# A decoder block on eight cores: the last states in pairs with three gated ones, the mask comparison kept through DRAM, and the feed-forward weights on GpSimd's queue

## The diff under test

The states form eight groups of two. The last three states, 13 to 15, and not two, get a gated C; their rows of C are loaded early and multiplied by the gate on GpSimd before the first state. VectorE's scans inside the stage come at every seventh pair up to state 12; scans and products of states 13, 14 and 15 follow the last weighted pair. The output weights, the residual rows and the query weights move to the third buffer of decays, so they load when its last pair is transposed; keys 0 and 1 load later, keys 2 after the first row maxima, keys 3 into the space of the context. Queries of group 0 are read back before groups 2 and 3 are stored. The comparison of the mask is written as bf16, stored in DRAM and read back; before, GpSimd read the mask again and compared it again. The feed-forward weights are loaded by GpSimd's queue, once keys 3 are there.

```diff
-SINGLE = 4
-GROUPS = tuple(tuple(range(n, n + GWIDE)) for n in range(0, NS - SINGLE, GWIDE))
-GROUPS += tuple((n,) for n in range(NS - SINGLE, NS))
+GROUPS = tuple(tuple(range(n, n + GWIDE)) for n in range(0, NS, GWIDE))
...
-        any_zero, ones = sb("any_zero", [P, 1]), sb("ones_col", [P, 1])
-        mask_in, zeros = (nc.alloc_sbuf_tensor_at(n, [P, LT, S2], t, offset=MASK_FIRST_AT)
-                          for n, t in (("mask_first", I32), ("mask_zeros", F32)))
+        any_zero, ones = sb("any_zero", [P, 1], BF16), sb("ones_col", [P, 1], BF16)
+        mask_in = nc.alloc_sbuf_tensor_at("mask_first", [P, LT, S2], I32, offset=MASK_FIRST_AT)
+        zeros = nc.alloc_sbuf_tensor_at("mask_zeros", [P, LT, S2], BF16, offset=ZEROS_FIRST_AT)
...
                 sp.dma_start(scratch["bcd"], xdbc[R:NX, 0:CH]).then_inc(bc_st, 16)
+                sp.wait_ge(s["mask_step"], 1)
+                sp.dma_start(scratch["zeros"].rearrange("t p n -> p t n"), zeros[:]).then_inc(bc_st, 16)
...
-    "Kg0": E_AT + 2 * ESLOT, "Kg1": E_AT, "Kg2": E_AT + ESLOT, "Kg3": DUT_AT,
+    "Kg0": E_AT, "Kg1": E_AT + ESLOT, "Kg2": DUT_AT, "Kg3": CTX_AT,
+    "w_out": E_AT + 2 * ESLOT, "wq": E_AT + 2 * ESLOT + 4096, "x_res": E_AT + 2 * ESLOT + 6144,
...
-        LAST = (NS - 2, NS - 1)
+LAST = (NS - 3, NS - 2, NS - 1)
...
-        SCANS_AT = [19 + PAIRS * n for n in range(10)] + [89, 94, 99, 104]
+        SCANS_AT = [19 + PAIRS * n for n in range(LAST[0])]
...
                 sp.dma_start(place[:], io["place"]).then_inc(s["place_loaded"], 16)
-                load_out(nc, sp, io, keep)
+                load_skip(nc, sp, io, keep)
                 for i, g in enumerate(SPREADS):
                     for j, (t, ld, done) in enumerate(((Bb, b_ld, "dbu_done"), (Cb, c_ld, "hc_done"))):
+                        if j and g[0] >= LAST[0]:
+                            continue
...
+                    if i == 0:
+                        for i, n in enumerate(LAST):
+                            if i == 0:
+                                sp.wait_ge(s["y_done"], 1)
+                            sp.dma_start(Cg[i][:, DB - 1, :], scratch["bcd"][NS + n:NS + n + 1, :].broadcast_to(
+                                [P, CH])).then_inc(s["c_rows"], 16)
+                sp.wait_ge(s["tiled_done"], pairs_of(SPANS * NS - 3))
+                load_out(nc, sp, io, keep)
                 sp.wait_ge(s["exp_done"], EXPS)
                 sp.dma_start(wv[:], io["WvT"].rearrange("(k p) n -> p k n", p=P)).then_inc(s["v_loaded"], 16)
-                sp.wait_ge(s["tiled_done"], pairs_of(SPANS * NS - 3))
+                sp.wait_ge(s["tiled_done"], pairs_of(SPANS * NS - 2))
                 load_keys(sp, io, Kg, k_ld, scratch, 0)
-                load_q_ones(0)
-                load_q_ones(1)
-                sp.wait_ge(s["tiled_done"], pairs_of(SPANS * NS - 2))
+                for g in range(G):
+                    load_q_ones(g)
+                sp.wait_ge(s["tiled_done"], ALL)
                 load_keys(sp, io, Kg, k_ld, scratch, 1)
-                sp.wait_ge(s["tiled_done"], ALL)
-                load_keys(sp, io, Kg, k_ld, scratch, 2)
-                load_q_ones(2)
-                load_q_ones(3)
                 sp.wait_ge(s["mult_done"], ALL)
                 sp.dma_start(negI[:], io["negI"]).then_inc(s["neg_loaded"], 16)
-                for g in range(G):
-                    store_q(g)
-                for g in range(G):
+                store_q(0)
+                store_q(1)
+                load_q(0)
+                store_q(2)
+                store_q(3)
+                for g in range(1, G):
                     load_q(g)
                 load_m(0)
+                load_keys(sp, io, Kg, k_ld, scratch, 2)
+                sp.wait_ge(s["v_in"], KT)
                 load_keys(sp, io, Kg, k_ld, scratch, 3)
-                load_ffn(nc, sp, io, keep)
+                sp.dma_start(keep["sel"][:], io["sel"]).then_inc(keep["sel_loaded"], 16)
...
-                    pool.tensor_tensor(Cg[i][:], ssm["gate"][:], spread(Cb, n), ALU.mult).then_inc(s["c_gated"], 1)
+                    C, gate = Cg[i], ssm["gate"]
+                    pool.wait_ge(s["c_rows"], 16 * len(LAST))
+                    pool.tensor_tensor(C[:, 0:DB - 1], gate[:, 0:DB - 1], C[:, DB - 1:DB, :].broadcast_to(
+                        [P, DB - 1, CH]), ALU.mult).then_inc(s["c_step"], 1)
+                    pool.wait_ge(s["c_step"], i + 1)
+                    pool.tensor_tensor(C[:, DB - 1], gate[:, DB - 1], C[:, DB - 1], ALU.mult).then_inc(
+                        s["c_gated"], 1)
...
-                pool.wait_ge(wl, 16 * OUT_LOADS)
+                pool.wait_ge(keep["dskip_loaded"], 16)
...
-                pool.wait_ge(s["step_done"], DB * NS)
-                gated_C(1)
-
-                for g in range(G):
-                    pool.wait_ge(q_ld[g], 16 * (len(RUNS) + 1))
-                pool.dma_start(mi[:], io["mask"].rearrange("(t p) n -> p t n", p=P)).then_inc(s["mask_loaded"], 16)
-                pool.wait_ge(s["mask_loaded"], 16)
                 pool.wait_ge(s["summed"], ALL)
-                for t in range(LT):
-                    pool.tensor_scalar(MB[:, t, :], mi[:, t, :], 0.0, None, ALU.is_equal).then_inc(s["mask_set"], 1)
+                pool.dma_start(MB[:], scratch["zeros"].rearrange("t p n -> p t n")).then_inc(s["mask_loaded"], 16)
+                pool.wait_ge(k_ld[3], 16 * (NPAIR + 2))
+                load_ffn(nc, pool, io, keep)
...
                 pe.wait_ge(s["mult_done"], ALL - 2)
+                pe.wait_ge(wl, 16 * OUT_LOADS)
...
-                        out_part(h[:, n % HB], k, stop=(i == 1 and k == DB - 1))
+                        out_part(hC if i == 0 else h[:, n % HB], k, stop=(n == NS - 1 and k == DB - 1))
...
                 for d in range(DB):
                     gated(0, d)
                 state_out(len(GROUPS) - 1)
-                for d in range(DB):
-                    own_scan(LAST[1], d)
-                    gated(1, d)
+                for i in (1, 2):
+                    for d in range(DB):
+                        own_scan(LAST[i], d)
+                        gated(i, d)
```

More of the change, by code:

```diff
@@ L243, in _ @@
                 sp.wait_ge(kb_st, 96)
-                sp.wait_ge(bc_st, 16)
+                sp.wait_ge(bc_st, 32)
                 for v in k_st:
@@ L691 @@
 DBU_AT, H_AT, HC_AT, B_AT, C_AT, PLACE_AT, SMALL_AT = 194048, 206336, 214528, 218624, 222720, 226816, 226848
-OWN_BASE, S_AT, DUT_AT, BM_AT = 40160, 60896, 89600, 118272
+OWN_BASE, S_AT, DUT_AT, BM_AT, CTX_AT = 40160, 60896, 89600, 118272, 27328
 ESLOT, KBYTES = 4 * 4 * LP // 2, 2 * HG * S2 + 24
-MASK_FIRST_AT, ZEROS_AT = 216448, 300
+MASK_FIRST_AT, ZEROS_FIRST_AT, ZEROS_AT = 216448, 206816, 300
 AT = {
     "V1": S_AT, "wv": S_AT + 26624,
-    "Kg0": E_AT + 2 * ESLOT, "Kg1": E_AT, "Kg2": E_AT + ESLOT, "Kg3": DUT_AT,
-    "mask_in": DUT_AT + 12832, "negI": DUT_AT + 25664, "x1T": DUT_AT + 25920,
+    "Kg0": E_AT, "Kg1": E_AT + ESLOT, "Kg2": DUT_AT, "Kg3": CTX_AT,
+    "w_out": E_AT + 2 * ESLOT, "wq": E_AT + 2 * ESLOT + 4096, "x_res": E_AT + 2 * ESLOT + 6144,
+    "negI": DUT_AT + 25664, "x1T": DUT_AT + 25920,
     "MB": W_AT, "qpart": W_AT + 6432, "qrest": W_AT + 9504, "x2": W_AT + 11552,
@@ L748, in out_buffers, with load_skip @@
 def out_buffers(nc, ctx, keep):
[L750 to L755, removed]
+    bump = lambda n, s: ctx.enter_context(nc.sbuf_tensor(n, s, F32))
+    keep["dskip"] = bump("out_dskip", [P, DB])
+    keep["Cg"] = [bump(f"C_gated{n}", [P, DB, CH]) for n in LAST[1:]]
+    for n, shape in (("w_out", [P, DB, D]), ("wq", [P, DK, D]), ("x_res", [P, LT, D])):
+        keep[n] = nc.alloc_sbuf_tensor_at("out_" + n, shape, F32, offset=AT[n])
+    keep["out_loaded"], keep["dskip_loaded"] = (ctx.enter_context(nc.semaphore(n)) for n in ("out_loaded", "dskip_loaded"))
+OUT_LOADS = 3
+LAST = (NS - 3, NS - 2, NS - 1)
+def load_skip(nc, sp, io, keep):
+    with nc.allow_non_contiguous_dma(reason="512 values once"):
+        sp.dma_start(keep["dskip"][:], io["D_skip"].rearrange("(k p) -> p k", p=P)).then_inc(keep["dskip_loaded"], 16)
 def load_out(nc, sp, io, keep):
     wl = keep["out_loaded"]
-    with nc.allow_non_contiguous_dma(reason="512 values once"):
-        sp.dma_start(keep["dskip"][:], io["D_skip"].rearrange("(k p) -> p k", p=P)).then_inc(wl, 16)
     sp.dma_start(keep["w_out"][:], io["WoutT"].rearrange("(k p) n -> p k n", p=P)).then_inc(wl, 16)
@@ L794, in middle @@
         place = at("place", [P, GWIDE], PLACE_AT)
-        Cg = [at("C_gated14", [P, DB, CH], OWN_BASE), at("C_gated15", [P, DB, CH], OWN_BASE + 2 * 4096)]
+        Cg = [at(f"C_gated{LAST[0]}", [P, DB, CH], OWN_BASE)] + keep["Cg"]
         V1, wv = here("V1", [P, KT, H, 2 * HD]), here("wv", [P, DK, D])
@@ L798, in middle @@
         Qg = [here(f"Qg{g}", [ROWS_B, HG, CH], BF16) for g in range(G)]
-        mi, MB, negI = here("mask_in", [P, LT, S2], I32), here("MB", [P, LT, S2], BF16), here("negI", [P, P], BF16)
```

(51 more changed lines are left out.)

## What the kernel has to compute

```python
# x: 2048 x 256; ctx: 1601 x 256; mask: 2048 x 1601, int32
u = silu(causal_conv4(x @ W_in_u.T));  gate = x @ W_in_gate.T          # 512 channels
dt, B, C = split(u @ W_x.T)                                            # 16 + 16 + 16
delta = softplus(dt @ W_dt.T + dt_bias);  A = -exp(A_log)              # A: 512 x 16 states
h[l] = exp(delta[l] * A) * h[l-1] + delta[l] * B[l] * u[l]             # for each of 16 states
y = (sum over states of h * C + D_skip * u) * silu(gate)
x = layernorm(x + y @ W_out.T)
s = (q @ k.T) / 4 - slope[head] * (query_pos - key_pos)                # 16 heads of 16
s = where(mask == 0, -inf, s);  e = exp(s - max(s))
x = layernorm(x + (e / (1 + sum(e)) @ v) @ W_o.T)
c = sigmoid(f) * in_c + sigmoid(i) * tanh(g)        # f, i, g: x @ w.T + in_c @ u.T + b
x = layernorm(x + tanh(x @ wo.T + c @ uo.T + bo))
```

## Baseline

| | us |
|---|---|
| median of three runs | 487.05 (485.79 to 495.79) |
| the profiled execution's own time | 486.82 |
| its span (slowest core) | 485.0 |
| PE, DVE, ACT, POOL busy | 407.9, 381.1, 314.6, 129.4 |
| DVE's weighted products, 112 | 130.6 |
| DVE's scans, 64 | 54.1 |
| PE's transposes of decays | 116.5 |
| ACT's decays, 124 full spans | 118.2 |

### Its profile

How to read it: one execution, slowest core, us unless ns; L and a number is a source line. 1 busy time by engine, 2 the same in 40 slices (tenths; PEclk the granted TensorE clock), 3 DMA queues, 4 the chain that set the end, 5 groups by cost and what they waited for, 6 DMA issues and landing times.

```text
span 485.0 us, 7043 instructions; the slowest of 8 cores (478.8 to 485.0 us)
## 1 busy us (share of the span) xinstructions
PE 407.9 (84%) x2682; PEld 244.3 (50%) x2682; DVE 381.1 (79%) x461; ACT 314.6 (65%) x472; POOL 129.4 (27%) x77
## 2 busy tenths in 40 slices
PE   2999977519599999999999988799775999898975
PEld 1554323209566656566655655368521444444554
DVE  0899789999378999999999999884488987761533
ACT  0676897557997979697887777331210656676723
POOL 0001000000070376766666667840034000000000
PEclk9999989855799999999999998799975999998979
DMA  7385002047170001102030101896332940000000
GB/s 182 105 202 184 0 0 65 1 65 73 36 150 12 2 9 36 39 7 45 3 43 2 45 0 25 130 132 90 98 135 44 159 142 2 1 2 2 1 3 22
DMA packets 22098, 27.77 MB, mean 57 GB/s; under 512 B 7974, under 2 KB 17271, under 8 KB 21656
## 3 DMA queue, kind: packets, MB, share of 16 engines
q1 hardware_dynamic: 20160, 24.60, 26.3%
q0 software_dynamic: 272, 1.64, 0.9%
q10 hardware_dynamic: 1632, 1.06, 0.8%
HBM read 23.97 MB, written 3.30 MB: 56 GB/s over the span
## 4 chain that ended last, share of the span: by engine, by line
PE 39%; DVE 19%; issue 9%; ACT 4%; SPq 1%; DMA 1%; DVEq 0%; ACTq 0%
PE tiled_ps L1139 10%; DVE weighted L1407 8%; PE sum_ps L1155 8%; PE pv_ps L1257 5%; DVE half L1438 5%; DVE h L1422 4%; PE exp_ps L1226 4%; PE max_ps L1202 3%; PE out_ps L1174 2%; PE h_ps L1167 1%; ACT PT L1042 1%; PE gate_ps L1384 1%; ACT decay L990 1%; ACT decay L1000 1%; PE max_ps L1246 1%
## 5 line engine op out<-in xcount | busy, mean ns | idle before, releaser
L1407 DVE TENSOR_TENSOR weighted<-tiled_ps,duT 128x1024 f32<-128x1024 f32 x112 | 130.6, 1211 | 16.8 <-PE tiled_ps L1139 16.7
L1139 PEld LDWEIGHTS tiled_ps<-ident,decay 128*128 128x128 f32 x896 | 101.0, 145 | 55.6 <-ACT decay L1000 36.2
L1139 PE MATMUL tiled_ps<-ident,decay 128*128 128x128 f32 x896 | 116.5, 283 | 7.1 <-ACT decay L990 5.0
L1000 ACT ACTIVATE decay<-S,A 128x896 f32<-128x896 f32 x124 | 118.2, 1033 | 0.0
L1042 ACT ACTIVATE PT<-exp_ps 128x512 f32<-128x512 f32 (+1 forms) x104 | 55.4, 599 | 42.4 <-PE exp_ps L1226 42.4
L1438 DVE TENSOR_REDUCE half<-max_ps 128x1 f32<-128x802 f32 x64 | 60.1, 986 | 17.1 <-PE max_ps L1202 16.7
L1155 PE MATMUL sum_ps<-weighted,Bm 128*2 128x512 f32 x448 | 62.8, 607 | 10.4 <-DVE weighted L1407 9.0
L1422 DVE TENSOR_TENSOR_SCAN h<-dA,h,dBu 128x256 f32<-128x256 f32 x64 | 54.1, 884 | 1.3 <-DVE h L1413 1.2
L1082 POOL TENSOR_TENSOR hC<-h,C_spread 128x512 f32<-128x512 f32 x28 | 35.8, 1278 | 65.8 <-DVE h L1422 65.8
L1202 PE MATMUL max_ps<-Kg,Qg 99*128 99x401 bf16 x128 | 36.6, 375 | 9.5 <-DVE half L1438 5.5
L1073 POOL TENSOR_TENSOR dBu<-du_own,B_spread 128x1024 f32<-128x1024 f32 x16 | 39.0, 2440 | 0.8 <-DMA B_spread<-scratch_bcd 0.8
(11 more groups left out here) (171 smaller groups left out, 496.7 us busy)
## 6 DMA issues: line engine op xcount, KB each, us to landing
Kg<-scratch_kd SPq DMA_DIRECT2D x24, 200.1 KB
scratch_kd<-kpart SPq DMA_DIRECT2D x6, 384.0 KB, 6.1
B_spread<-scratch_bcd SPq DMA_DIRECT2D x8, 256.0 KB, 5.1
C_spread<-scratch_bcd SPq DMA_DIRECT2D x8, 256.0 KB, 4.4
xT<-in_xT_before SPq DMA_DIRECT2D x4, 451.0 KB, 9.6
mask_first<-in_mask SPq DMA_DIRECT2D x1, 1601.0 KB, 14.3
mask_in<-in_mask POOLq DMA_DIRECT2D x1, 1601.0 KB, 8.3
ctx<-in_ctxT SPq DMA_DIRECT2D x3, 512.0 KB, 9.3
```

The lines of the kernel that those rows point to most:

```text
L1000: act.activation(E[:, q % EB, d, :], S[:, d, p * SW:(p + 1) * SW], ACT.Exp, scale=A[:, d, n:n + 1]).then_inc(s["exp_done"], 1)
L1139: mm = pe.transpose(tiled[p % TB][:, j, d * P:(d + 1) * P], E[:, (SPANS * n + b * SPANS // NB) % EB, d, at:at + P], keep["ident"][:])
L1407: dve.tensor_tensor(W[:, p % WB], tiled[p % TB][:], duT[:, 2 * i:2 * i + 2, :], ALU.mult).then_inc(s["mult_done"], 1)
```

## On the chip

Change in run time: -2.6%.

The changed kernel takes 472.73 us (median of four runs, 471.66 to 484.62). Against the kernel before, the ratio is 0.9741 (95% interval 0.9707 to 0.9775): faster by 2.6%. A second timing of the same kernel beside the kernel before gave 0.9749 (0.9696 to 0.9801). A few runs of both kernels were disturbed, and the ratios leave those out. The profiled execution took 471.66 us, its span is 469.6 us (core 1), against 485.0 us (core 7).

The account below looks back on a forecast made before the run. The prediction took VectorE to set the pace in the stage of the sixteen states. It summed 486.5 - 13.0 (last states) + 3.5 (projection) = 477.0 us, with a range from 471.0 to 485.0.

Parts of the forecast that it names:

- The last states at the steady pace: End of the stage of states: 21 pairs of blocks taking 46.5 us would need 33.5 at VectorE's steady pace, -13.0 us.
- three reasons: Parts of the 13 us surplus: a fourth state's squeezed scans, two more group boundaries, scans meeting GpSimd's products.
- The projection of a third state: TensorE's projection before the first normalization: four more parts for the third gated state, +3.5 us, from eight taking 7.07.
- The scans of the third state: Behind the last group: about 2.7 us of VectorE's time, hidden by TensorE's remaining products of y.
- The output weights just in time: Loads starting about 11 us before use, the last having taken 6.7 us to land, should arrive just in time.
- Loading the first queries earlier: First query group loaded ahead of later stores: about 1 us returned, held against late transfers and not summed.
- The kept mask is off the path: Mask handling: no cost or gain counted, since no mask value is zero and the masked products don't run.
- The feed-forward weights on GpSimd's queue: GpSimd's feed-forward loads: off the path, nothing counted, as the weights are wanted only after the last maxima.

## Review

### Why the prediction was right, and where a step of it was wrong

**The outcome.** 477.0 us was forecast, with 471 to 485 as the range; 472.73 us was measured. The sum forecast a gain of 9.5 us; the measured ratio of 0.9741 is some 12.6 us of 486.5. The main cause of the outcome is the end of the stage of states, where the stretch from the group product of states 10 and 11 to the last group's product fell from 53.35 to 40.24 us: VectorE has fewer scans ahead of the last pair and GpSimd hardly holds them, GpSimd's y is ready in time, and no group boundary cuts TensorE's sums. The projection behind it gave 3.45 us back, and 3.3 us came from a place that the prediction had put off the path.

**The last states at the steady pace, -13.0 us: right in size, partly by luck.** The prediction compared the last states with VectorE's steady pace of 22.36 us for two states, and expected 13.0 us; 13.1 us came on the slowest cores. In the changed kernel the pace held for the first two states, 22.35 us; the last two took 17.89, since only one state's scans, and not two's, lie ahead of their last pair. All four at the steady pace would be 44.7 us, a gain of 8.6. The prediction came to 13.0 because it set only three of the four states against that pace. That the figures agree within 0.1 us is partly luck: the cores of the kernel before took 50.5 to 53.4 us, and by the medians of the eight cores the gain is 11.5 us (51.8 to 40.2). The prediction gave three reasons without a share for each. On the slowest cores, on the way from the kernel before to the change, the steps are: the third gated state, with the change's transfers, 5.2 us (53.35 to 48.12; by the medians 3.5); scans spaced by seven pairs 4.0 us (to 44.15); pairs of states 3.9 us (to 40.24).

**Why squeezed scans cost time.** A scan here reads two large operands from SBUF, and where GpSimd's product of B ran beside it, it was held until that was nearly over: two scans took 1.38 us alone and 3.22 to 3.80 us against GpSimd's product of 2.4 to 2.8 us. In the kernel before, four of the eight pairs of scans inside this stretch were held, for 7.4 us in all. With single groups and three gated states, moving only the scans of states 11 and 12 back to pairs 94 and 99 brought two such collisions back and put the last weighted product 4.0 us later. VectorE's weighted products, which read only one operand from SBUF and the other from PSUM, stay at 1.21 us on average in both kernels. The Trainium skill's page "SBUF — State Buffer", sections "Who interferes with whom" and "Summary: rules for kernel authors", says that a VectorE instruction with two SBUF inputs contends with a GpSimd instruction that reads SBUF, and that the one that issues second blocks fully until the first finishes; the trace agrees for the scans, with 3.80 against 1.38 us.

**What the prediction did not see there: spacing alone wins nothing.** It named GpSimd only as what VectorE's scans run into, and not for y. In the kernel before, with nothing but its scans spaced, the last weighted product came 6.9 us earlier (43.94 for 50.88 us) and the kernel was still 1.3% slower: the scans of state 13, the last ungated state, came late, GpSimd's product, sum and gate of y came behind them, and TensorE stood 7.32 us until y was there. The projection behind it, at a granted clock of 0.74, took 13.99 us and not 10.39. In the change with only two gated states it was the same: TensorE waited 3.98 us for y, and the stretch was 49.50, not 40.24 us. The third gated state does not only move VectorE's work. It takes state 13 out of GpSimd's sum, so that y is ready about when the last pair is: in the changed kernel TensorE waits 0.32 us for it. GpSimd's y is thus still in the chain of waits there.

**Group boundaries.** With only the last two pairs of states split into single groups, the stretch grew by 3.9 us. A state has an odd number of pairs, seven, and TensorE sums pairs by two; a group of one state therefore ends in the middle of a bunch, where TensorE waits for ScalarE's copy of the sum and VectorE then for TensorE: 2.1 us at one of the two added boundaries and 2.4 us at the other. A group of two states ends between bunches.

**The projection of a third state, +3.5 us: right.** 10.39 us became 13.84 us, that is +3.45, with 3.62 us for the first gated state's products and 7.07 us for the other two's; a second profile of the change, at a granted clock of 0.93 in this stretch, had 14.8 us. The scans of the third state, put at about 2.7 us, took 4.29 us, because they started beside GpSimd's last product for y; that stayed hidden, as TensorE was busy through all of the 13.84 us.

**The output weights just in time: right, with room to spare.** Their last load, issued at 296.07 us, landed in 4.4 us (6.7 in the kernel before), about 5 us before the first product that needs these loads, at 305.69 us; no product waited for it. Loading the first queries earlier was to return about 1 us, which the sum did not count: the stretch up to the first maxima product became 0.6 us shorter (12.85 us or more on every core before, at most 12.6 in both profiles of the change), but no run undid that part alone, so it is not shown to be the cause.

**"The kept mask is off the path": wrong.** The prediction put the mask at nothing, because no mask value is zero and the masked products don't run; the 3.3 us gained behind the first maxima are what the sum lacks. The masked products indeed don't run, but GpSimd's comparison of the mask did run in the kernel before, for 8.5 us beside the first row maxima. It held one or two of VectorE's eight-column operations behind these maxima, so that the pair took 2.5 to 4.3 us on the eight cores and not 0.34 us, and the first exponent product waited for them. From the first maxima product to the first exponent product it is 26.09 us before and 22.78 after; the pair of operations is 2.95 us of that difference. With GpSimd's comparison, and its reading of the mask, put back into the change it was 27.34 us, and on the eight cores 26.5 to 28.0 us for 21.5 to 23.0. The kernel went from a ratio of 0.975 to 0.987, some 6 us; what lies outside this stretch is not traced. GpSimd now only issues the transfer from DRAM (0.88 us, before the maxima). On a second point the Trainium skill's page "SBUF — State Buffer" has a rule in the section "Who interferes with whom": a `tensor_scalar` can enter a mode that takes the shared port, while a `tensor_reduce` on this chip never contends. The trace agrees: with the comparison put back, the `tensor_scalar` took 0.63 to 3.80 us on the eight cores for 0.17, and the `tensor_reduce` right before it took 0.17 us inside GpSimd's comparison. The `tensor_tensor` behind it, with both inputs in SBUF, was held too, for 3.20 us, but ended about 1 us before the comparison did in the trace, sooner than a block until the first finishes would have it.

**The feed-forward weights on GpSimd's queue: off the path, right as far as the times show.** From the first exponent product to the end it is 111.60 us before and 111.48 after.

**What stays open.** The 1.7 us by which the time up to the group product of states 10 and 11 was shorter is not explained as a gain: the changed kernel itself had 269.00 and 270.47 us for it in two profiles. That the third gated state is worth 5.2 us holds with squeezed scans and single groups; with spaced scans and pairs it is 9.3 us, so the three shares depend on the order in which the parts are taken. The 5.2 us also hold the transfers that the change moved, since no run took these alone. Why the cores of the kernel before differ by 3 us in this stretch, and those of the changed kernel by less than 0.1, is open.

### What to carry to other kernels

Work that GpSimd does beside VectorE is not free merely because nobody waits for its result: look for short VectorE operations that take microseconds (here scans, a `tensor_tensor` with two SBUF inputs and a `tensor_scalar`), and see what GpSimd is doing at that moment. When the pace of a stage rises, follow the slower side chain (here GpSimd's sum of y) to its end before counting the gain, and give the last steps of that chain another way out. Let group boundaries fall between the bunches in which an engine consumes its input.

### What the runs showed of the hardware that was not expected

An operation of 128 x 8 elements, 0.17 us alone, took up to 4.1 us on one core of the kernel before, while GpSimd compared the mask; its size was no protection. And a stall of TensorE cost twice here: where it stood 7.32 us for GpSimd's y, in the kernel before with spaced scans, the next four products took 2.07 us at a granted clock of 0.50 (1.2 GHz) where they take 1.13 us in the changed kernel, and the projection behind them took 13.99 us at 0.74 and not 10.39 at 1.00. Where it stood 3.98 us, in the change with two gated states, the four products took the same 2.07 us at 0.50, and the projection 13.53 us at 0.77.
